# Attention projection as three fp32r products instead of one fp32 product, with another order of work in each slot

**Trace summary.** How to read it: one execution, slowest core, us unless ns; L and a number is a source line. 1 busy time by engine, 2 the same in 40 slices (tenths; PEclk the granted TensorE clock), 3 DMA queues, 4 the chain that set the end, 5 groups by cost and what they waited for, 6 DMA issues and landing times. The chain is left out here.

```text
span 1461.7 us, 25231 instructions
## 1 busy us (share of the span) xinstructions
PE 1379.6 (94%) x8629; PEld 1227.8 (84%) x8629; DVE 1175.4 (80%) x3477; ACT 1046.1 (72%) x1703; POOL 718.4 (49%) x634
## 2 busy tenths in 40 slices
PE   3999999999999999999999999999999999999964
PEld 2788899888989898887888989898898988889853
DVE  5888777788797887879888797888979788796785
ACT  3688677786687777767777687776767777786644
POOL 1443544546543554455545443655455445445544
PEclk9999999999999999999999999999999999999998
DMA  7201000011000000111100000001100000020001
GB/s 248 62 30 33 1 1 1 1 48 40 15 19 1 16 4 1 52 33 47 37 1 19 1 19 2 30 23 47 52 19 19 1 1 19 1 62 1 29 10 60
DMA packets 47981, 40.57 MB, mean 28 GB/s; under 512 B 18120, under 2 KB 46060, under 8 KB 47852
## 3 DMA queue, kind: packets, MB, share of 16 engines
q1 hardware_dynamic: 47852, 38.95, 8.7%
HBM read 30.56 MB, written 8.39 MB: 27 GB/s over the span
## 5 line engine op out<-in xcount | busy, mean ns | idle before, releaser
L539 ACT ACTIVATE gh<-hid,cols 128x512 fp32r<-128x512 f32 x384 | 265.3, 691 | 312.8 <-PE hid L714 309.7
L722 PE MATMUL ff<-w2h,gh 128*128 128x256 f32 x1536 | 453.4, 295 | 0.0
L726 PE MATMUL ff<-w2h,gl 128*128 128x256 f32 x1536 | 434.9, 283 | 0.0
L724 PE MATMUL ff<-w2l,gh 128*128 128x256 f32 x1536 | 433.1, 282 | 0.0
L712 PE MATMUL hid<-hth,w1h 128*128 128x512 f32 x768 | 314.1, 409 | 29.6 <-DVE htl L1211 11.8
L988 DVE TENSOR_TENSOR gl<-hid,gh 128x512 fp32r<-128x512 f32 x336 | 229.4, 685 | 118.1 <-ACT hid L540 113.2
L714 PE MATMUL hid<-hth,w1l 128*128 128x512 f32 x768 | 304.2, 396 | 0.0
L713 PE MATMUL hid<-htl,w1h 128*128 128x512 f32 x768 | 303.7, 395 | 0.0
L722 PEld LDWEIGHTS ff<-w2h,gh 128*128 128x128 f32 x1536 | 290.1, 189 | 7.8
L724 PEld LDWEIGHTS ff<-w2l,gh 128*128 128x128 f32 x1536 | 289.9, 189 | 7.2
L726 PEld LDWEIGHTS ff<-w2h,gl 128*128 128x128 f32 x1536 | 289.3, 188 | 0.0
(11 more groups left out here) (118 smaller groups left out, 2360.9 us busy)
## 6 DMA issues: line engine op xcount, KB each, us to landing
u<-in_x_dram SPq DMA_DIRECT2D x16, 512.0 KB, 4.4
out_dram<-u SPq DMA_DIRECT2D x16, 512.0 KB, 2.9
xb<-in_x_dram SPq DMA_DIRECT2D x15, 512.0 KB, 3.8
u<-in_L_gnn_W_dram SPq DMA_DIRECT2D x3, 1024.0 KB, 5.9
wh<-in_L_gnn_W_dram SPq DMA_DIRECT2D x3, 1024.0 KB, 6.0
adj_a<-in_adj_dram SPq DMA_DIRECT2D x16, 128.0 KB, 2.6
adj_t<-in_adj_dram SPq DMA_DIRECT2D x16, 128.0 KB, 2.3
g_row<-in_L_gnn_g_dram SPq DMA_DIRECT2D x2, 384.0 KB, 9.2
```

The lines of the kernel that those rows point to most:

```text
L539: act.activation(gh[:, m % 4], hid[:, m % 2], ACT.Gelu, bias=cols[:, c:c + 1])
L722: pe.matmul(ff[:, t], gh[:, m % 4, n], w2h[:, l, m], start=(m == 0 and t % 2 == 0), stop=False, skip_group_check=True)
L724: pe.matmul(ff[:, t], gh[:, m % 4, n], w2l[:, l, m], start=False, stop=False, skip_group_check=True)
L726: a = pe.matmul(ff[:, t], gl[:, m % 4, n], w2h[:, l, m], start=False, stop=(m == M - 1), skip_group_check=True)
```

**Timings so far.**

- time, median of 3 runs: 1462.35 us (1462.16 to 1462.95)
- the profiled execution's own time: 1463.45 us
- its span: 1461.7 us
- PE busy: 1379.6 us (94%), 8629 records
- PEld busy: 1227.8 us (84%)
- DVE busy: 1175.4 us (80%)
- ACT busy: 1046.1 us (72%)
- POOL busy: 718.4 us (49%)

**Task.**

```python
def _L1_gnn_ref(h, W, a, adj):
    Wh = jnp.matmul(h, W)
    s_i = Wh @ a[:F_out, 0]
    s_j = Wh @ a[F_out:, 0]
    e = _leaky(s_i[:, :, None] + s_j[:, None, :])
    e = jnp.where(adj > 0, e, jnp.float32(-9000000000000000.0))
    attention = jax.nn.softmax(e, axis=1)
    return _leaky(jnp.einsum('bij,bjf->bif', attention, Wh))

x = _layernorm(x + _L0_gnn_ref(x, adj, ...))      # three layers: attention, layer norm, gelu MLP, layer norm
x = _layernorm(x + _L1_gnn_ref(x, W, a, adj))
```

**Modification.** W is split once into `gwh` and `gwl`, and the turned rows in each slot into `uth` (ScalarE) and `utl` (VectorE, the new step `ut_low`); the projection is then high by high, high by low and low by high. The projected rows have one room instead of two, so a group's rows may be written only when those of the group before have been added to its output. The raw W lies in the room of `gpw`, the staging of weights in `u`. Steps whose PSUM bank was free when `ut` was copied now wait for `utl`. Apart from that, steps change places in the slot list of every compute engine.

```diff
--- before.py
+++ after.py
@@ -116,7 +116,8 @@
         w1l = sb("w1l", [P, LAYERS, KD, F], F32R)
         w2h = sb("w2h", [P, LAYERS, M, D], F32R)
         w2l = sb("w2l", [P, LAYERS, M, D], F32R)
-        gw = sb("gw", [P, KD, D])
+        gwh = sb("gwh", [P, KD, D], F32R)
+        gwl = sb("gwl", [P, KD, D], F32R)
 
         NCOL = LAYERS * (M + 2 * KD)
         cols = sb("cols", [P, NCOL])
@@ -166,8 +167,9 @@
         nb = {n: sb(f"nb_{n}", [P, T]) for n in norm_names}
 
         u = sb("u", [P, BUFS, T, D])
-        wh = sb("wh", [P, 2, T, D])
-        ut = sb("ut", [P, KD, NT])
+        wh = sb("wh", [P, T, D])
+        uth = sb("uth", [P, KD, NT], F32R)
+        utl = sb("utl", [P, KD, NT], F32R)
         adj_t = sb("adj_t", [P, T, nodes], I32)
 
         col_rows = adj_t[0:NCOL, :, :].rearrange("p t n -> p (t n)").bitcast(F32)[:, 0:P]
@@ -177,14 +179,15 @@
         gss = sb("gss", [P, T, nodes])
         gex = sb("gex", [P, T, nodes])
         gpw = sb("gpw", [P, T, P])
+        gw = gpw[:, :, :].rearrange("p t n -> p (t n)").rearrange("p (k d) -> p k d", k=KD)
         gread = sb("gread", [P, T, D], BF16)
         gmx = sb("gmx", [P, T])
         grs = sb("grs", [P, T])
         gri = sb("gri", [P, T])
         grsel = sb("grsel", [P, T, per_tile])
 
-        stage = [u[:, 0:2, :, :].rearrange("p a t d -> p (a t d)"), wh[:, :, :, :].rearrange("p a t d -> p (a t d)")]
-        beta_tmp = u[:, 2, 0:LAYERS, :]
+        stage = [u[:, 0:2, :, :].rearrange("p a t d -> p (a t d)"), u[:, 2:4, :, :].rearrange("p a t d -> p (a t d)")]
+        beta_tmp = wh[:, 0:LAYERS, :]
 
 
         hid = ps("hid", [P, 2, NT])
@@ -210,7 +213,7 @@
             hid_done gelu_done gl_ready mlp2_done ff_done ff_added x_scaled x_ready
             wa_col_ready wa_turned wa_ready u_added gscores_in gsj_ready m01_ready gpairs_done gpairs_summed gleaky
             gmax_done gshifted gexp_done gsums_done gsum_inverse ghalf_inverse gprobs
-            au_done ut_ready gmix_done gmix_scaled gmix_leaky out_added""".split()
+            au_done ut_ready utl_ready gw_split gmix_done gmix_scaled gmix_leaky out_added""".split()
         S = {n: sem(n) for n in names}
         x_in = [sem(f"x_in{i}") for i in range(BUFS)]
         x0_in = sem("x0_in")
@@ -250,7 +253,7 @@
 
         def gat_room(n):
 
-            return wh[:, buf_of(n) % 2]
+            return wh[:, :, :]
 
         def wh_banks(j):
 
@@ -313,7 +316,7 @@
                     sp_eng.dma_start(adj_t[:], adj_g[0]).then_inc(S["adj_t_in"], 16)
                     sp_eng.dma_start(gat_w[:], gat_a.rearrange("(o d) c -> o (d c)", o=1).broadcast_to(
                         [P, 2 * D])).then_inc(S["gw_in"], 16)
-                    sp_eng.dma_start(gw[:], gat_W.rearrange("(k p) d -> p k d", p=P)).then_inc(S["gw_in"], 16)
+                    sp_eng.dma_start(gw, gat_W.rearrange("(k p) d -> p k d", p=P)).then_inc(S["gw_in"], 16)
 
             for o_sem in out_in:
                 sp_eng.sem_inc(o_sem, 16)
@@ -501,10 +504,10 @@
 
                 if j.tail:
                     gat_columns(j.gat_soft)
+                    out_sum()
                     mlp_deviation()
-                    out_sum()
+                    u_deviation()
                     x_bias()
-                    u_deviation()
                     u_sum()
                     gat_probabilities(j.gat_soft)
                     out_deviation()
@@ -517,12 +520,12 @@
                     continue
                 out_sum()
                 mlp_deviation()
+                gat_columns(j.gat_soft)
                 spread_columns()
-                gat_columns(j.gat_soft)
                 mix_deviation()
+                out_deviation()
                 x_bias()
                 u_sum()
-                out_deviation()
                 u_deviation()
                 gat_probabilities(j.gat_soft)
                 probabilities()
@@ -563,7 +566,7 @@
                         return
                     for k in range(KD):
                         act.wait_ge(S["au_done"], upto_gat(j.gat_wh, KD, k + 1))
-                        act.activation(ut[:, k], big_k[:, k], ACT.Copy).then_inc(S["ut_ready"], 1)
+                        act.activation(uth[:, k], big_k[:, k], ACT.Copy).then_inc(S["ut_ready"], 1)
 
                 def u_norm():
                     if j.gat_stats is None:
@@ -580,8 +583,8 @@
                         return
 
                     w = gat_room(j.gat_wh)
-                    if group_of(j.gat_wh) >= 2:
-                        act.wait_ge(S["out_added"], upto_gat(j.gat_wh) - 2)
+                    if group_of(j.gat_wh) >= 1:
+                        act.wait_ge(S["out_added"], upto_gat(j.gat_wh) - 1)
                     for h in range(2):
                         act.wait_ge(S["gmix_done"], upto_gat(j.gat_wh, 2, h + 1))
                         act.activation(w[:, 2 * h:2 * h + 2], wh_banks(j)[:, 2 * h:2 * h + 2], ACT.Copy,
@@ -684,13 +687,13 @@
                 turned_rows(0)
                 turned_rows(1)
                 gelus(7)
+                exps()
+                gat_scaled()
                 gat_exp()
                 wa_out()
-                exps()
+                out_norm(j.gat_out)
                 u_norm()
-                gat_scaled()
                 next_gelu()
-                out_norm(j.gat_out)
 
 
         @block.tensor
@@ -773,7 +776,7 @@
                     if before.mix is not None:
                         pe.wait_ge(S["htl_ready"], upto(before.mix, KD))
                     elif before.gat_wh is not None:
-                        pe.wait_ge(S["ut_ready"], upto_gat(before.gat_wh, KD))
+                        pe.wait_ge(S["utl_ready"], upto_gat(before.gat_wh, KD))
                     for k in range(KD):
                         for t in range(T):
                             a = pe.matmul(big_k[:, k, t * P:(t + 1) * P], u[:, b, t, k * P:(k + 1) * P], gpw[:, t],
@@ -802,7 +805,8 @@
                     if j.gat_wh is None:
                         return
 
-                    pe.wait_ge(S["ut_ready"], upto_gat(j.gat_wh, KD))
+                    pe.wait_ge(S["utl_ready"], upto_gat(j.gat_wh, KD))
+                    pe.wait_ge(S["gw_split"], 2)
                     if j.tail:
                         pe.wait_ge(S["ff_added"], upto(jobs - 1, 2))
                     elif j.mix is not None:
@@ -815,8 +819,13 @@
                         pe.wait_ge(S["gmix_leaky"], upto_gat(before.gat_wh, 2))
                     for t in range(T):
                         for k in range(KD):
-                            a = pe.matmul(wh_banks(j)[:, t], ut[:, k, t * P:(t + 1) * P], gw[:, k], start=(k == 0),
-                                          stop=(k == KD - 1))
+                            n = slice(t * P, (t + 1) * P)
+                            pe.matmul(wh_banks(j)[:, t], uth[:, k, n], gwh[:, k], start=(k == 0 and t % 2 == 0),
+                                      stop=False, skip_group_check=True)
+                            pe.matmul(wh_banks(j)[:, t], uth[:, k, n], gwl[:, k], start=False, stop=False,
+                                      skip_group_check=True)
+                            a = pe.matmul(wh_banks(j)[:, t], utl[:, k, n], gwh[:, k], start=False,
+                                          stop=(k == KD - 1), skip_group_check=True)
                         if t % 2:
                             a.then_inc(S["gmix_done"], 1)
 
@@ -904,25 +913,25 @@
                     next_half()
                     continue
                 first_half(1)
+                first_half(2)
                 au()
-                first_half(2)
                 probs_turn()
                 second_half(0)
                 first_half(3)
                 mixing()
                 second_half(1)
                 first_half(4)
+                pair_spread()
+                wa_turn()
                 second_half(2)
-                pair_spread()
                 first_half(5)
-                wa_turn()
                 first_half(6)
+                gat_pairs()
                 z_turn()
-                gat_pairs()
                 second_half(3)
                 first_half(7)
+                second_half(4)
                 wu()
-                second_half(4)
                 next_half()
                 second_half(5)
                 last_half(6)
@@ -1126,11 +1135,23 @@
                         dve.wait_ge(S["gpairs_summed"], upto_gat(n) - 1)
                     pair_scores(u[:, buf_of(n)], gat_w[:], gsc, 0.0, S["gscores_in"], upto_gat(n, 2, 1), (0, 1), gread)
 
+                def ut_low():
+                    if j.gat_wh is None:
+                        return
+                    for k in range(KD):
+                        dve.wait_ge(S["ut_ready"], upto_gat(j.gat_wh, KD, k + 1))
+                        dve.tensor_tensor(utl[:, k], big_k[:, k], uth[:, k].bitcast(F32), ALU.subtract).then_inc(
+                            S["utl_ready"], 1)
+
                 def wa_columns():
 
```

(20 more changed lines are left out.)

**Effect.** The edit cost 1.8% of the run time.

The changed kernel takes 1489.43 us (median of 4 runs, 1487.07 to 1491.44) against 1462.26 us for the kernel before on the same chip: ratio 1.0184, 95% interval 1.0166 to 1.0203. It is 27 us slower. The profiled execution has a span of 1489.1 us.

A forecast was written before the change was run, and what follows sets the result against it. TensorE was taken to set the pace, busy 1379.6 of 1461.7 us, so added waits add time. Terms -8 +16 +16 -4 +5 -2 = +23 us gave 1485 us, range 1467 to 1497.

The forecast's parts named there:

- First wait: Main loop: mixing product waits for VectorE's new subtraction behind the MLP statistics, 1.3 to 1.4 us in twelve slots, 16 us.
- Second wait: Main loop: output's normalisation ahead of u's on ScalarE delays the next gelu's low half 1.3 us in twelve slots, 16 us.
- The term for absorption: Later waits absorb perhaps 4 us of both added losses, the mixing product's and the late gelu low half's.
- The product's gain: Projection on TensorE: fp32r products save about 0.65 us in each of 16 groups, 10 us, 8 in the main loop.
- The tail: Four attention slots in a latency chain: subtractions and single room cost about 5 us, against 2 us saved.
- The minus: Tail: the cheaper product saves 2 us there.
- The other side: ScalarE and VectorE reach both places early in most slots, only the cheaper product shows: 1454 us; chance of faster 0.10.

**Why the prediction was right, and which of its terms were off.**

**Outcome.** The forecast was 1485 us (1467 to 1497) and slower; the kernel took 1489.4 us against 1462.3, ratio 1.0184 (1.0166 to 1.0203). The main cause is two waits of TensorE for VectorE, each made by the place of one step in a fixed list, 29 us together in the chains of waits. The sum came out close in part by luck: in the main loop the two waits gave 15.9 and 13.6 us (forecast 16 and 16), smaller waits about -4 (forecast -4, for another reason), TensorE's busy time -3.6 (forecast -8), and the tail +5.4 (forecast +3). The second wait was put too high and the tail too low, and the clock and the side effects of the waits, which ate half of the gain, had no term.

**First wait: the mixing product behind the low half of the turned rows.** The forecast put 1.3 to 1.4 us into each of twelve slots, 16 us, because the subtraction stands behind the MLP statistics on VectorE and the mixing product needs the same PSUM bank. The trace has 15.9 us in 12 waits, the longest 1.3. With that step alone moved ahead of the statistics, the wait vanished from the trace and the kernel took 1476.7 us, 12.7 us less. The step held in cause and in size. The other 3 us: another wait for a low half grew by 1.6 us, and TensorE's busy time rose by 1.8 us, with two more spells of its lower clock.

**Second wait: the first low half of the next gelu.** The forecast said that ScalarE's 2.07 us for the output's normalisation, now ahead of u's, would make u late for VectorE and push the gelu's low half, last in its list, by 1.3 us in twelve slots: 16 us. The move is seen as forecast: counted from the start of the first normalisation, the low half began after 1293.73 - 1287.38 = 6.35 us before and after 1317.57 - 1309.90 = 7.67 us now, 1.3 us later. The wait grew from 9.0 to 22.1 us, 13.1 us. With only u's normalisation and the gelu put back ahead of the output's it was 8.5 us and the kernel took 1472.3 us, 17.2 us less. With the fp32 product kept and only the orders changed, the kernel took 1476.8 us, 13.5 us over the kernel before. So the place of the output's normalisation is the cause; the size was 3 us high in waits. That edit moved the gelu as well as u's rows, and that u's rows are the ones that bind is read from the trace, in the next paragraph.

A page of the Trainium skill bears on this: "TensorE: Matmul & The Clock Gate", in the section "Architectural detail: the array is 16× 32×32, not 1× 128×128", has VectorE and ScalarE work strictly first in, first out. The trace agrees: ScalarE ended the gelu at 1316.49 us, and VectorE took up its low half at 1317.57, only behind all of u's scores and two small steps of the softmax, none of which it needs.

**The term for absorption was right in number and mostly not in cause.** The forecast took 4 us off because later waits would absorb part of both. One wait did shrink by that much, the one for the low half made by the line L988 before and L997 after. In the main loop, the kernel before, the changed one, and the changed one with both places put right (and the tail's):

```profile
PE hid L712 <- DVE gl L988: 7.3, 7, 2.0
```

```profile
PE hid L715 <- DVE gl L997: 2.9, 3, 1.3
```

```profile
PE hid L715 <- DVE gl L997: 4.6, 9, 1.3
```

It fell by 4.4 us, but with both added waits gone it is still 2.7 us below the kernel before. So about 1.7 us were absorbed, and the other 2.7 go with something else in the change, most likely other steps that it moves: with the fp32 product and only the orders changed this wait fell too, to 3.3 us. Which of the moved steps does it is not separated.

**The product's gain was sized right, and little of it reached the time.** The forecast had 0.65 us for each group, 8 us in the main loop. With the changed product in the slot orders of before, the two stand in the same place between the same neighbours. The fp32 projection starts at 1340.79 us, and behind it the kernel before has

```profile
1344.05 0.47 PE L722 MATMUL ff<-w2h,gh 128*128 128x256 f32 x1
1344.36 0.28 PE L724 MATMUL ff<-w2l,gh 128*128 128x256 f32 x1
```

The 24 fp32r products there:

```profile
1360.63 0.28 PE L823 MATMUL side<-gwh,uth 128*128 128x256 f32 x1
...
1363.46 0.27 PE L725 MATMUL ff<-w2h,gh 128*128 128x256 f32 x1
1363.57 0.28 PE L727 MATMUL ff<-w2l,gh 128*128 128x256 f32 x1
```

From the projection's first start to the second start behind it these are 3.57 and 2.94 us: 0.63 us for a group, 7.6 us for twelve. The forecast reached its figure from lengths that include the end of the last product, which overlaps the next one, but on both sides alike. In the changed kernel, at its new place, the projection takes 2.72 us from first start to next start.

TensorE's busy time in the main loop fell by 3.6 us only. One more spell of the lower clock than in the kernel before takes about 1.7 of the missing 4 us (next point). Another 1.6 us go with the twelve waits of the mixing product: with these waits gone the busy time was 1.8 us higher, although the two extra spells of that run alone make 3.4. The rest is not accounted for.

**The clock had no term.** After a 1.76 us wait for the late gelu half TensorE was granted the lower level, 0.50, from 604 to 607 us. The changed kernel has three such spells in the main loop, behind waits of 2.11, 1.76 and 1.76 us. The kernel before has two as well, behind waits of 1.96 and 1.74 us for another low half:

```profile
664.84 0.50 PE L712 MATMUL hid<-hth,w1h 128*128 128x512 f32 x1 [1.96 <-DVE gl L988]
...
1365.29 0.50 PE L712 MATMUL hid<-hth,w1h 128*128 128x512 f32 x1 [1.74 <-DVE gl L988]
```

```profile
650.00:675.00 25.00, 23.04 (x130) 19.63 (x129) 21.62 (x57) 15.44 (x27) 17.81 (x15) 0.93 0.13 43
```

A spell is a 25 us slice with a mean clock of 0.93 in place of 1.00, about 1.7 us. The clock's share of the change's loss is therefore the difference of one spell, not all three. With u's normalisation and the gelu put back there is none, and TensorE's busy time there is 4.6 us less. That is why this edit gave 17.2 us where the wait it took away was 13.6. Not every wait of this size is followed by such a spell: eight others of 1.74 to 1.77 us in the changed kernel are not, and what decides between them is open. The same page of the Trainium skill, in "What's actually happening", says that the throttled level is the default and that activity releases it. The trace agrees so far: the level fell behind an idle stretch and rose again while TensorE worked (0.50 from 604 to 607 us, 0.95 from 607 to 610).

**The tail.** The forecast was +5 for the new step and the single room, -2 for the cheaper product, +3 in all. The tail grew by 5.4 us. The minus failed. The four tail projections hold TensorE for 3.62, 3.72, 5.30 and 3.72 us before, 16.4 in all, and for 5.12, 5.29, 4.18 and 3.01 us after, 17.6 in all: 1.2 us more, not 2 less. What differs is the clock. The second and third of the kernel before, then the second and fourth of the changed kernel, in the stretches view:

```profile
1425.10:1428.82 3.72, 3.72 (x16) 2.95 (x16) 2.79 (x12) 0.79 (x2) 2.11 (x3) 1.00 0.12 25
1436.90:1442.20 5.30, 5.30 (x17) 4.03 (x15) 4.15 (x10) 0.90 (x2) 2.64 (x3) 0.68 0.17 57
```

```profile
1451.55:1456.84 5.29, 5.29 (x25) 5.29 (x25) 4.27 (x17) 1.01 (x2) 1.51 (x4) 0.50 0.01 3
1473.21:1476.22 3.01, 3.00 (x24) 2.81 (x24) 2.02 (x11) 1.79 (x4) 0.82 (x1) 1.00 0.29 98
```

Three of the four met the full clock before; of the changed kernel's, only the last did, and it is 0.7 us shorter than the fp32 product. With the new step moved to the front of the tail's list, the tail still took 61.75 us (63.5 in the changed kernel, 58.1 before). How the remaining 3.7 us divide between the clock, the subtraction and the single room was not separated.

**The other side.** The strongest way to a faster kernel was said to be 1454 us, if both places fell into slack. They did not. But with both places put right (and the tail's) the same product gave 1456.0 us, ratio 0.9947 (0.9934 to 0.9961), against the kernel before. That is near the 1454 us, but the terms differ: about 7.6 us from the product, 3.4 from the two spells of the lower clock that the kernel before has and this one does not, 1.9 less idle time of TensorE in the main loop, and 3.8 lost in the tail.

**What to carry to other kernels.**

When TensorE is busy for nearly the whole span, cost a change of order by finding, for each step that moves, what now stands behind it in the same engine's list and when TensorE asks for that; here the rows of one slot were enough to size the first wait to 0.1 us in sixteen and the second to 3. A cheaper product that needs a new helper step must bring its place along: the same arithmetic was 1.8% slower with the helper and one normalisation in the wrong places, and 0.5% faster with them right, though 3.4 us of that came from the clock. Take the gain of a cheaper chain of matmuls from its first start to a later start that both versions share, neighbours included, and expect a wait of a microsecond or two to cost more than itself, 1.7 us more here, when the clock falls behind it.

**What was unexpected of the hardware.**

The lower clock level showed up in the middle of a main loop in which TensorE is busy for 96% of the time: 0.50 from 604 to 607 us, behind an idle stretch of 1.76 us. Products of 512 columns followed each other every 0.42 us there, and every 0.24 us from 608.90 us on. The kernel before has two such spells too, so part of what looks like a fixed cost of its products is the clock.

An fp32 product of 256 columns takes 3.26 / 8 = 0.41 us at full clock, start to next start, where an fp32r product takes 2.72 / 24 = 0.11. The product that follows the fp32 ones also gives way late, after 0.31 us (1344.05 to 1344.36) where 0.11 is usual (1363.46 to 1363.57). At the lower level the split product stays the cheaper one. Four fp32 records of the third tail group of the kernel before lie wholly at 0.50:

```profile
1438.68 1.91 PE L818 MATMUL ff<-gw,ut 128*128 128x256 f32 x4
```

```profile
1438.00:1440.90 2.90, 2.90 (x9) 2.27 (x8) 2.12 (x6) 0.90 (x2) 0.34 (x1) 0.50 0.00 0
```

The last record of these is 0.63 us long, so they start 0.43 us apart. A product is two of them, which makes about 6.8 us for eight, an estimate, against the measured 5.29 us for the 24 fp32r products at 0.50.
